# Gridding the FFN weights on three engines, and O ahead of W in the first attention

### What does this kernel compute?

```python
# first attention (x here is the layernorm of the residual stream)
A = jnp.maximum(jnp.abs(masked.sum(axis=0)), 1.0)
O = jnp.einsum('hst,bthe->bshe', A, V).reshape(b, s, dim)
Y = (O - mu) / jnp.sqrt(var + GN_EPS) * gn_gamma + gn_beta   # mu, var: of each row of O
W = jax.nn.relu(x @ wg_w)
return W * Y @ wo_w
...
# first FFN: both products with operands rounded to fp8 (e4m3fn)
scale_w = jnp.maximum(jnp.max(jnp.abs(w)) / FP8_MAX, 1e-06)
w8 = (w / scale_w).astype(jnp.float8_e4m3fn)
...
h = jnp.square(jax.nn.relu(_fp8_matmul(x2d, w_fc)))
out = _fp8_matmul(h, w_proj)
```

### What was edited?

The scaling of both matrices moves to ScalarE, the exponent mask stays on VectorE, and the other three operations move to GpSimd: for the first matrix in the first attention, for the second in the FFN stage, both right behind rstd in GpSimd's order. On TensorE the O matmuls stand ahead of the W matmuls. On VectorE the first mask stands between the statistics of O and the first pass over Y. The tiles get places of their own.

```diff
--- before.py
+++ after.py
@@ -120,6 +120,16 @@
     return nc.vector.tensor_tensor(out, v, magic, ALU.subtract)
 
 
+def grid_on_pool(nc, pool, done, count, v, magic, out):
+
+    nc.gpsimd.tensor_scalar(magic, magic, FP8_MIN_NORMAL, FP8_GRID, ALU.max, ALU.mult).then_inc(done, 1)
+    pool.wait_ge(done, count + 1)
+    nc.gpsimd.tensor_tensor(v, v, magic, ALU.add).then_inc(done, 1)
+    pool.wait_ge(done, count + 2)
+    nc.gpsimd.tensor_tensor(out, v, magic, ALU.subtract).then_inc(done, 1)
+    return count + 3
+
+
 class Fp8:
 
 
@@ -127,6 +137,10 @@
         self.WFC8 = T.view(18432, 1024).bitcast(BF16).rearrange("p (c n) -> p c n", c=DC)
         self.WPROJ8 = T.view(19456, 1024).bitcast(BF16).rearrange("p (f d) -> p f d", f=L0_FC)
         self.SC = T.view(20480, 64)
+        self.WFCV = T.view(30720, 2048)
+        self.WPROJV = T.view(32768, 2048)
+        self.WFCM = T.view(34816, 2048)
+        self.WPROJM = T.view(36864, 2048)
         self.amax = self.SC[:, 0:4]
         self.top = self.SC[0:1, 4:8]
         self.scale = self.SC[:, 8:12]
@@ -173,10 +187,9 @@
     s_mm, a_ready, o_mm, w_mm, w_ready, wy_ready = map(sem, ("l0a_s_mm", "l0a_a", "l0a_o_mm", "l0a_w_mm", "l0a_w", "l0a_wy"))
     wy_turned, wyT_ready, out_mm, gn_done = map(sem, ("l0a_wy_turned", "l0a_wyT", "l0a_out_mm", "l0a_gn_done"))
     amax_ready, amax_turned, scale_ready, scale_spread, inv_ready = map(sem, ("l0a_amax", "l0a_amax_turned", "l0a_scale", "l0a_spread", "l0a_inv"))
+    scaled_ready, magic_ready, grid_done = sem("l0a_scaled"), sem("l0a_magic"), sem("l0a_grid")
     X, PS = T.X, T.PS
     F = Fp8(T)
-    WV = T.view(20544, 2048)
-    MAGIC = T.view(14336, 2048)
 
     KT = T.view(0, L0_H * N).rearrange("p (h n) -> p h n", h=L0_H)
     QT = T.view(2048, L0_H * N).rearrange("p (h n) -> p h n", h=L0_H)
@@ -229,10 +242,15 @@
                 act.wait_ge(q_mm, k + 1)
                 nc.scalar.activation(QT[:, k // 2, (k % 2) * HALF:(k % 2 + 1) * HALF], PS[:, 4 + k, :],
                                      ACT.Copy).then_inc(q_ready, 1)
+            act.wait_ge(inv_ready, 1)
+            nc.scalar.activation(F.WFCV[:, :], T.wfc[:, :, :].rearrange("p c n -> p (c n)"), ACT.Copy,
+                                 scale=F.inv[:, 0:1]).then_inc(scaled_ready, 1)
             for k in range(4):
                 act.wait_ge(w_mm, k + 1)
                 nc.scalar.activation(W[:, 2 * k:2 * k + 2, :], PS[:, 4 + k, :].rearrange("p (b d) -> p b d", b=2),
                                      ACT.Relu).then_inc(w_ready, 1)
+            nc.scalar.activation(F.WPROJV[:, :], T.wproj[:, :, :].rearrange("p f d -> p (f d)"), ACT.Copy,
+                                 scale=F.inv[:, 1:2]).then_inc(scaled_ready, 1)
             for k in range(2 * DC):
                 act.wait_ge(wy_turned, k + 1)
                 nc.scalar.activation(WYT[:, k // 2, (k % 2) * HALF:(k % 2 + 1) * HALF], PS[:, 4 + k, :],
@@ -247,6 +265,10 @@
             nc.gpsimd.tensor_copy(T.ident16[:, :], T.ident[:, :]).then_inc(half_set, 1)
             pool.wait_ge(half_set, 2)
             rstd_on_pool(nc, pool, T, var_ready, rstd_ready, 2)
+            pool.wait_ge(magic_ready, 1)
+            wfc8 = F.WFC8[:, :, :].rearrange("p c n -> p (c n)")
+            grid_on_pool(nc, pool, grid_done, 0, F.WFCV[:, :], F.WFCM[:, :], wfc8)
+            pool.wait_ge(grid_done, 3)
 
         @block.tensor
         def _(pe):
@@ -292,14 +314,6 @@
                                          start=(b == 0), stop=(b == B - 1))
                 t.then_inc(s_mm, 1)
             spread_max(nc, pe, T, F, 1, 0, 2, 2, 3, amax_ready, amax_turned, scale_ready, scale_spread)
-            pe.wait_ge(q_ready, 4)
-            pe.wait_ge(wg_in, 16)
-            for b in range(B):
-                for c in range(DC):
-                    t = nc.tensor.matmul(PS[:, 4 + b // 2, (b % 2) * D:(b % 2 + 1) * D], T.XNT[:, c, b * S:(b + 1) * S],
-                                         T.wg[:, c, :], start=(c == 0), stop=(c == DC - 1))
-                if b % 2:
-                    t.then_inc(w_mm, 1)
             for h in range(L0_H):
                 pe.wait_ge(a_ready, 2)
                 pe.wait_ge(inv_ready, 1)
@@ -307,6 +321,14 @@
                     nc.tensor.matmul(PS[:, 2 * h + g, :], AT[:, h, :],
                                      V[:, h, 4 * g:4 * g + 4, :].rearrange("p b e -> p (b e)"),
                                      start=True, stop=True).then_inc(o_mm, 1)
+            pe.wait_ge(q_ready, 4)
+            pe.wait_ge(wg_in, 16)
+            for b in range(B):
+                for c in range(DC):
+                    t = nc.tensor.matmul(PS[:, 4 + b // 2, (b % 2) * D:(b % 2 + 1) * D], T.XNT[:, c, b * S:(b + 1) * S],
+                                         T.wg[:, c, :], start=(c == 0), stop=(c == DC - 1))
+                if b % 2:
+                    t.then_inc(w_mm, 1)
             pe.wait_ge(w_ready, 4)
             for c in range(DC):
                 for b in range(B):
@@ -351,16 +373,11 @@
             steps.settle()
             nc.vector.tensor_scalar(AT[:, :, :], AT[:, :, :], 1.0, None, ALU.max).then_inc(a_ready, 2)
             make_scales(nc, dve, steps, T, F, 1, 0, 2, 2, 3, amax_turned, scale_ready, scale_spread, inv_ready)
-
-            def weights_to_grid(w, which, target):
-                steps.mark(nc.vector.tensor_scalar(WV[:, :], w, F.inv[:, which:which + 1], None, ALU.mult))
-                steps.settle()
-                steps.mark(to_fp8_grid(nc, steps, WV[:, :], MAGIC[:, :], target))
-                steps.settle()
-
-            weights_to_grid(T.wfc[:, :, :].rearrange("p c n -> p (c n)"), 0, F.WFC8[:, :, :].rearrange("p c n -> p (c n)"))
             dve.wait_ge(o_mm, 4)
             row_stats(nc, steps, T, lambda b: O_banks[:, :, b, :], GN_EPS, var_ready)
+            dve.wait_ge(scaled_ready, 1)
+            nc.vector.tensor_scalar(F.WFCM[:, :].bitcast(U32), F.WFCV[:, :].bitcast(U32), EXP_BITS, None,
+                                    ALU.bitwise_and).then_inc(magic_ready, 1)
             dve.wait_ge(gn_in, 32)
             for b in range(B):
                 steps.mark(nc.vector.scalar_tensor_tensor(out=Y[:, b, :].rearrange("p (h e) -> p h e", h=L0_H), in0=O_banks[:, :, b, :],
@@ -375,7 +392,10 @@
             dve.wait_ge(w_ready, 4)
             for b in range(B):
                 nc.vector.tensor_tensor(Y[:, b, :], Y[:, b, :], W[:, b, :], ALU.mult).then_inc(wy_ready, 1)
-            weights_to_grid(T.wproj[:, :, :].rearrange("p f d -> p (f d)"), 1, F.WPROJ8[:, :, :].rearrange("p f d -> p (f d)"))
+            dve.wait_ge(scaled_ready, 2)
+            steps.mark(nc.vector.tensor_scalar(F.WPROJM[:, :].bitcast(U32), F.WPROJV[:, :].bitcast(U32), EXP_BITS, None,
+                                               ALU.bitwise_and))
+            steps.settle()
             for k in range(4):
                 dve.wait_ge(out_mm, k + 1)
                 nc.vector.tensor_tensor(X[:, 2 * k:2 * k + 2, :], X[:, 2 * k:2 * k + 2, :],
@@ -389,6 +409,7 @@
     dequant_ready, x8_ready, x8_turned, x8T_ready = map(sem, ("l0f_dequant", "l0f_x8", "l0f_x8_turned", "l0f_x8T"))
     fc_mm, r_ready, h_ready = map(sem, ("l0f_fc_mm", "l0f_r", "l0f_h"))
     inv_ready, v_ready, h8_ready, proj_mm, x_done = map(sem, ("l0f_inv", "l0f_v", "l0f_h8", "l0f_proj_mm", "l0f_x"))
+    grid_done = sem("l0f_grid")
     X, PS = T.X, T.PS
     H = T.view(0, L0_FC * N).rearrange("p (f n) -> p f n", f=L0_FC)
     H8 = T.view(8192, L0_FC * N // 2).bitcast(BF16).rearrange("p (f n) -> p f n", f=L0_FC)
@@ -404,6 +425,8 @@
         @block.gpsimd
         def _(pool):
             rstd_on_pool(nc, pool, T, var_ready, rstd_ready, 1)
+            wproj8 = F.WPROJ8[:, :, :].rearrange("p f d -> p (f d)")
+            grid_on_pool(nc, pool, grid_done, 0, F.WPROJV[:, :], F.WPROJM[:, :], wproj8)
 
         @block.tensor
         def _(pe):
@@ -424,6 +447,7 @@
                 t.then_inc(fc_mm, 1)
             spread_max(nc, pe, T, F, 2, 3, 1, 7, 6, amax_ready, amax_turned, scale_ready, scale_spread)
             pe.wait_ge(r_ready, 2 * L0_FC)
+            pe.wait_ge(grid_done, 3)
             for f in range(L0_FC):
                 pe.wait_ge(h8_ready, f + 1)
                 for b in range(B):
```

More of the change, by code:

```diff
@@ L294, in _ @@
             spread_max(nc, pe, T, F, 1, 0, 2, 2, 3, amax_ready, amax_turned, scale_ready, scale_spread)
+            for h in range(L0_H):
+                pe.wait_ge(a_ready, 2)
+                pe.wait_ge(inv_ready, 1)
+                for g in range(2):
+                    nc.tensor.matmul(PS[:, 2 * h + g, :], AT[:, h, :],
+                                     V[:, h, 4 * g:4 * g + 4, :].rearrange("p b e -> p (b e)"),
+                                     start=True, stop=True).then_inc(o_mm, 1)
             pe.wait_ge(q_ready, 4)
@@ L302, in _ @@
                     t.then_inc(w_mm, 1)
[L303 to L309, removed]
             pe.wait_ge(w_ready, 4)
```

### What did one profiled run look like?

How to read it: one execution, slowest core, us unless ns; L and a number is a source line. 1 busy time by engine, 2 the same in 40 slices (tenths; PEclk the granted TensorE clock), 3 DMA queues, 4 the chain that set the end, 5 groups by cost and what they waited for, 6 DMA issues and landing times. The chain is left out here.

```text
span 1220.6 us, 15543 instructions
## 1 busy us (share of the span) xinstructions
PE 848.0 (69%) x5957; PEld 591.7 (48%) x5958; DVE 582.4 (48%) x1194; ACT 284.5 (23%) x458; POOL 137.5 (11%) x107
## 2 busy tenths in 40 slices
PE   5643432589996736167879999999996356397884
PEld 4431221144453635055668856666683245285553
DVE  2887886557773376302343212222128647732223
ACT  2103211044443016033411111111112122011320
POOL 0000040000001070000005000000044000132005
PEclk8966556589998777668869999999998768688998
DMA  8000046322200001733189001111122532252223
GB/s 273 1 0 1 0 108 132 113 73 73 67 25 19 1 26 26 152 97 97 46 315 404 11 22 35 35 36 38 31 65 70 128 95 72 62 161 70 87 74 103
DMA packets 83377, 99.04 MB, mean 81 GB/s; under 512 B 33721, under 2 KB 73641, under 8 KB 80425
## 3 DMA queue, kind: packets, MB, share of 16 engines
q1 hardware_dynamic: 78202, 87.90, 24.0%
q0 software_dynamic: 3072, 8.39, 2.1%
q10 hardware_dynamic: 2032, 1.77, 0.5%
HBM read 70.37 MB, written 23.72 MB: 77 GB/s over the span
## 5 line engine op out<-in xcount | busy, mean ns | idle before, releaser
L1509 PE MATMUL PS<-arena,XN 128*128 x368 | 139.9, 523 | 11.1 <-ACT XN L1581 9.3
L782 DVE TENSOR_REDUCE arena<-PS 128x2 f32<-128x512 f32 x128 | 82.0, 684 | 51.9 <-PE PS L674 50.9
L1461 PE MATMUL PS<-XNT,arena 128*128 128x256 f32 x448 | 105.0, 394 | 0.9 <-ACT CTX L1587 0.9
L1509 PEld LDWEIGHTS PS<-arena,XN 128*128 128x128 f32 x368 | 67.2, 193 | 72.1 <-issue 66.4
L1719 DVE TENSOR_TENSOR CTX<-CTX,PS 128x640 f32<-128x640 f32 (+1 forms) x46 | 26.7, 579 | 152.6 <-ACT CTX L1595 152.6
L1461 PEld LDWEIGHTS PS<-XNT,arena 128*128 128x128 f32 x448 | 88.4, 199 | 14.2 <-ACT CTX L1587 1.7
L745 ACT ACTIVATE arena<-PS 128x1024 f32<-128x1024 f32 x64 | 65.6, 1025 | 122.3 <-PE PS L694 122.3
L674 PE MATMUL PS<-arena 97*128 97x256 bf16 x256 | 49.4, 308 | 46.8 <-DMA arena<-arena 42.0
L1528 PE MATMUL PS<-arena,XN 128*128 x322 | 77.3, 380 | 1.6 <-DVE XN L1723 1.6
L102 POOL TENSOR_TENSOR rstd<-vareps,minus_half 128x8 f32<-128x8 f32 x10 | 16.6, 1656 | 496.6 <-DVE vareps L81 496.6
L1683 DVE TENSOR_TENSOR arena<-CTX,PS 128x256 f32<-128x256 f32 x56 | 23.6, 421 | 99.8 <-ACT CTX L1575 99.7
(11 more groups left out here) (267 smaller groups left out, 1402.3 us busy)
## 6 DMA issues: line engine op xcount, KB each, us to landing
arena<-in_l2f_gate_up SPq DMA_DIRECT2D x10, 1280.0 KB
arena<-scr_l SPq DMA_DIRECT2D x64, 192.0 KB
arena<-in_l2f_down SPq DMA_DIRECT2D x10, 640.0 KB
scr_l<-arena SPq DMA_DIRECT2D x24, 256.0 KB, 3.5
CTX<-slot_rows SPq DMA_DIRECT2D x46, 128.0 KB
arena<-scr_k SPq DMA_DIRECT2D x24, 192.0 KB
arena<-scr_q SPq DMA_DIRECT2D x24, 192.0 KB
arena<-arena SPq DMA_DIRECT2D x1, 3584.0 KB, 23.0
```

The costliest lines, as they stand in the source:

```text
L782: nc.vector.tensor_reduce(MX[:, b, PC * k:PC * k + PC], PS[:, n % 2, :].rearrange("p (c s) -> p c s", c=PC), AX.X, ALU.max).then_inc(probe ...
L1461: t = nc.tensor.matmul(PS[:, n % 4, half * QUARTER:(half + 1) * QUARTER], WSGU[p // 4][:, c, half * cols + starts[k]:half * cols + starts[ ...
L1509: i = nc.tensor.matmul(GU[:, lo:hi], ROWST[:, t % 2, c, :], WGU[:, bass.ds(expert[t], 1), c, lo:hi], start=(c == 0), stop=(c == DC - 1))
```

### What were the times without the change?

| | before |
|---|---|
| median of 3 executions | 1221.22 us (1216.86 to 1224.03) |
| span of the profiled execution | 1220.6 us |
| TensorE busy, matmuls | 848.0 us, 69% |
| VectorE busy | 582.4 us, 48% |
| ScalarE busy | 284.5 us, 23% |
| GpSimd busy | 137.5 us, 11% |

### What happened to the run time?

Change in run time: +1.9%.

The changed kernel takes 1244.65 us (median of 4, 1241.5 to 1248.9) beside 1222.62 us of before on the same chip: 1.0188 times as long, 95% interval 1.0151 to 1.0226. It is slower, as forecast, by about 22 us instead of 14, and lies 3.65 us above the forecast range.

What follows compares the result with a forecast made beforehand. It took VectorE and TensorE alternating on one chain as the bound. 1221.2 us plus 4 in the first attention and 11 in the FFN stage gave about 1236; it predicted 1235 us, range 1225 to 1241.

Steps and rivals of the forecast that it cites:

- The gain of the order: First attention: O matmuls ahead of W start the statistics of O about 6.5 us earlier, saving about 5.2 us.
- GpSimd keeps VectorE out: Both stages: VectorE held beside GpSimd's passes; second pass over Y costs about 9 us, FFN normalisation ends about 11 us later.
- The size of the passes: GpSimd, both stages: two passes at 4.52 us and one at 3 to 4.5, about 12.5 us for each matrix.
- the sum: Whole kernel: 1221.2 plus net loss of 4 us in first attention plus 11 in FFN, about 1236 us.
- The way to the other side: VectorE's operations get between or beside GpSimd's passes, only the 5.2 us saving remains, 1216 us; chance of faster 0.08.

### Why was the prediction right in its direction and too low?

**The gain of the order.** Forecast: O ahead of W starts the statistics of O about 6.5 us earlier, and 5.2 us are saved. In the changed kernel the statistics started at 45.24 us where they had started at 50.67, and the second pass over Y at 53.16 instead of 57.47: 5.4 and 4.3 us earlier. Part of the rest went to O itself, which took 5.32 us instead of 3.60, with a granted clock of 0.50 up to 43 us, and VectorE waited for it. With the order alone changed the kernel took 1221.4 us, 0.998 times before: VectorE gridded the first matrix until 49.6 us, and in that profile the output projection took 9.35 us at a granted clock of 0.76 of full speed, where it had taken 7.14 at 1.00. On this path the order by itself is worth nothing that can be measured.

**GpSimd keeps VectorE out: right in kind, and the main cause.** In the FFN stage the normalisation of X took 18.04 us beside GpSimd's three passes, before 2.67. With the same passes on VectorE, and all else as changed, the kernel took 1224.1 us, 1.002 times before (0.9995 to 1.0045), about 20.6 us less than with them on GpSimd. In the attention the forecast had the second pass over Y held until GpSimd was done. That missed in part: only its first operation was held, for 3.24 us, and the pass took 6.01 us instead of 3.26. W*Y behind it took the rest, 11.25 us instead of 2.77, with one operation held under each of GpSimd's two adds.

With the normalisation of the FFN stage reading rstd from PSUM, so that only one operand came from SBUF, its eight operations took 3.22 us under the same GpSimd pass: it is the way into SBUF that is contended. The Trainium skill says in SBUF — State Buffer, "Who interferes with whom", that a VectorE operation in a mode that uses both ports on one tile contends with GpSimd and that the one that comes second is blocked, that one that reads two tiles from SBUF contends with a GpSimd operation that reads SBUF, and that one with at most one SBUF input outside those modes doesn't contend. The trace agrees for the normalisation, with 18.04 us as a tensor_scalar from SBUF to SBUF against 3.22 with one operand in PSUM.

**The size of the passes: the step that failed.** The prediction put GpSimd's three passes at about 12.5 us for each matrix, from an add of 4.52 us and a first pass (max, then multiply) taken as 3 to 4.5. The two adds took 4.5 to 4.7 us; the first pass took 7.1. The three together are 16.4 us in the attention and 16.1 in the FFN stage. The Trainium skill's GPSIMD Engine Reference, "Engine selection", calls GpSimd roughly line-rate with one input and about two times slower than VectorE with two. The adds agree with its second half (4.5 us, VectorE 2.29); the first pass does not agree with its first half (7.1 us, VectorE 1.23), and the measurement decides.

**What that makes of the sum.** In the FFN stage the forecast was 11 us, and it was 15.4: the three passes less two of the eight operations, done between passes. In the attention the forecast was a net loss of 4 us, and it was 8.7. Of that, 6.8 us stand at the end of W*Y (70.46 us instead of 63.53, in a stage that began 0.1 us later), as GpSimd ended at 68.2 us and not at 62. Besides its longer passes it had begun later than forecast, at 51.6 us and not 49.6: rstd of O started about 1 us later than the forecast has it, behind the longer O, and took 2.49 us instead of 1.64, beside VectorE's mask of 1.22 us. The other 1.9 us are the output projection, 9.02 us instead of 7.14, at a granted clock of 0.79 instead of 1.00; the prediction had no term for that. TensorE had mostly waited since 52 us, but what set the clock isn't shown: with the passes on VectorE the projection took 7.14 us at 1.00, with the order alone 9.35 at 0.76.

**The way to the other side.** It needed VectorE to work beside the passes. That happened only in part: the second half of the first pass over Y, with O in PSUM, wasn't held, and six of the eight operations of the second pass over Y started, at their usual 0.47 us each, in the last 2.4 us of GpSimd's first pass. When GpSimd was made to wait until X was rounded, the kernel took 1237.8 us: 8.5 us came back in the FFN stage, and two squarings of 1.22 us stretched to 4.98 and 4.28 us kept the rest.

### What carries over to other kernels?

Before giving elementwise work to an idle GpSimd, list the VectorE operations that will run beside it. Here those with both operands in SBUF waited for the end of GpSimd's adds, and a tensor_scalar from SBUF to SBUF for the end of its first pass too (18.04 us instead of 2.67). 5.8 us of VectorE work became 16 us on GpSimd, during which VectorE could do little else. Done by VectorE itself, in a wait that it had anyway, the same work cost the FFN stage nothing (86.79 us with and without it). Where overlap can't be avoided, an operand in PSUM let VectorE go on (3.22 us). It helps only that operation: the FFN stage still took 95.52 us, as the next operations were held.

### What was not expected?

- GpSimd's tensor_scalar with two arithmetic operations took 7.1 us for 128x2048, longer than its add of two tiles of that size (4.5).
- That pass, from 51.59 to 58.70 us, held an operation with two SBUF operands for only 3.24 us; it ended at 56.40 and the other seven followed at 0.47 us each, six of them started while the pass still ran. In the two other kernels with the same passes in the attention it again ended 4.8 us after the pass had started. A tensor_scalar of VectorE was held 7.28 us, to the end of the same kind of pass. The page SBUF — State Buffer of the Trainium skill says, in "SBUF: two separate sides", of both kinds of operation that whichever starts first has the shared ports for the whole instruction. For the second of these the trace agrees, for the first it doesn't. Why wasn't tried.
- It works the other way too: in the kernel with rstd in PSUM the last GpSimd pass took 5.36 us instead of 4.50, as a VectorE operation that had waited under the pass before ended only at 104.01 us.
- With O first, O took 5.3 to 5.4 us in the profiles of the changed kernel, of the order alone and of the passes on VectorE, with a granted clock of 0.50 for part of it (from 39.7 to 43 us in the changed kernel, from 43.4 to 46 with the order alone), where W, started at the same point, had run at 1.00. What sets this was left open. With the order alone nothing waited for it; in the changed kernel VectorE waited 5.57 us for O, so up to 1.7 us of it are on the path.
